# Score maxima of an attention kernel: from full-array products to 32-row strips, with the mask in 64-row strips

### What is the reference?

```python
def layer0(x, ctx, mask):                     # 4 x 1024 x 256, 4 x 64 x 256
    q, k, v = heads(x @ Wq.T + bq), heads(ctx @ Wk.T + bk), heads(ctx @ Wv.T + bv)
    score = where(mask, -inf, einsum('bhqd,bhkd->bhqk', q, k) / 4)
    o = merge(softmax(score) @ v) @ Wo.T + bo
    return layer_norm(x + o) * gamma + beta

def layer1(q_in, ctx):
    # the same with its own weights, and a causal mask (query >= key)
    a = layer_norm(merge(softmax(scores) @ V) + q_in) * ln_g + ln_b
    return gelu(a @ W1.T + b1) @ W2.T + b2 + a
```

### What was edited?

A head has 16 rows. The products for the maxima now take 32 rows (two heads) at a time as their contraction, and 2 heads x 64 keys = 128 columns, so that `kb_hi` shrinks to two heads wide. One block (128 tokens) has eight such products in place of two. They are in two groups g: strips 0 and 1 of the rows into the two banks of `psS`, strips 2 and 3 into those of `psA`. The bank alternates from product to product. The mask is put there first, by products of 64 rows by 256 columns, one per bank; in layer 0 the mask rows are now held twice, in both halves of the partitions. The reduction of a group reads both banks. Since `psA` also holds the projected queries, group 1 of the first block waits for `q_lo_ready`. Twelve instead of 17 small products run at the start, the memset of half of `mask_raw` goes, and later small products that keep the engine at work go to `psP` instead of `psA`.

```diff
-    part("tile")[MROW:] = np.tile(np.eye(KEYS), (1, HC))
-    part("head")[:] = r[:, None] // DH == np.arange(HC)[None]
+    part("tile")[:] = np.tile(np.eye(KEYS), (2, 4))
+    part("head")[:] = r[:, None] // DH % 2 == np.arange(2)[None]
...
-        kb_hi = [sb(f"kb{l}_hi", [P, KC, HC * KEYS], F32R) for l in range(2)]
+        kb_hi = [sb(f"kb{l}_hi", [P, KC, 2 * KEYS], F32R) for l in range(2)]
...
+        def max_bank(g):
+            return psS if g == 0 else psA
...
-                sp.dma_start(mask_raw[MROW:, :], src).then_inc(loaded["mask"], 16)
+                for rows in (slice(0, MROW), slice(MROW, P)):
+                    sp.dma_start(mask_raw[rows, :], src).then_inc(loaded["mask"], 16)
...
-            hold_clock(psS[:, 0, :], 17)
+            hold_clock(psS[:, 0, :], 12)
...
-                for c in range(KC):
+                for g in range(2):
+                    bank = max_bank(g)
                     if i > 0:
-                        wait(pe, mx_ready[l], t.count(SUB * KC, KC * (i - 1) + c + 1))
-                    last = pe.matmul(psS[:, c, :], q_hi[l][:, c, tok], kb_hi[l][:, c, :], start=True, stop=not masked)
+                        wait(pe, mx_ready[l], t.count(SUB * 2, 2 * (i - 1) + g + 1))
+                    elif g == 1:
+                        wait(pe, q_lo_ready[l], t.count(KC, KC))
                     if masked:
-                        last = pe.matmul(psS[:, c, :], nm[:, tok], tile_id[:], start=False, stop=True)
+                        for b in range(2):
+                            rows = slice(MROW * b, MROW * (b + 1)) if l == 0 else slice(MROW, P)
+                            pe.matmul(bank[:, b, 0:4 * KEYS], nm[rows, tok], tile_id[rows, :], start=True, stop=False)
+                    for c in range(KC):
+                        for b in range(2):
+                            rows = slice(QROW * (2 * g + b), QROW * (2 * g + b + 1))
+                            last = pe.matmul(bank[:, b, 2 * KEYS * c:2 * KEYS * (c + 1)], q_hi[l][rows, c, tok], kb_hi[l][rows, c, :],
+                                             start=not masked, stop=not masked or c == KC - 1)
                     last.then_inc(sn_ready[l], 1)
...
-                        wait(pe, q_lo_ready[0], tx.count(KC, KC))
-                        hold_clock(psA[:, 0, :], 3)
+                        hold_clock(psP[:, 0, :], 3)
...
-            dve.memset(mask_raw[0:MROW, :], 0).then_inc(set_up, 1)
...
-                for c in range(KC):
+                for g in range(2):
                     if t is not None:
-                        wait(dve, sn_ready[l], t.count(SUB * KC, KC * i + c + 1))
-                        dve.tensor_reduce(mx[l][:, i, c * HC:(c + 1) * HC], psS[:, c, :].rearrange("p (h k) -> p h k", k=KEYS),
+                        wait(dve, sn_ready[l], t.count(SUB * 2, 2 * i + g + 1))
+                        dve.tensor_reduce(mx[l][:, i, :].rearrange("p (c r h) -> p r c h", c=KC, h=2)[:, 2 * g:2 * (g + 1)],
+                                          max_bank(g)[:, :, 0:4 * KEYS].rearrange("p b (c h k) -> p b c h k", c=KC, k=KEYS),
                                           AXX, ALU.max).then_inc(mx_ready[l], 1)
...
-                    pool.tensor_tensor(kb_hi[l][:, c, :].rearrange("p (h s) -> p h s", h=HC),
-                                       src.unsqueeze(1).to_broadcast([P, HC, KEYS]),
-                                       head[:].unsqueeze(2).to_broadcast([P, HC, KEYS]), ALU.mult).then_inc(kb_ready[l], 1)
+                    pool.tensor_tensor(kb_hi[l][:, c, :].rearrange("p (h s) -> p h s", h=2),
+                                       src.unsqueeze(1).to_broadcast([P, 2, KEYS]),
+                                       head[:].unsqueeze(2).to_broadcast([P, 2, KEYS]), ALU.mult).then_inc(kb_ready[l], 1)
```

More of the change, by code:

```diff
@@ L66 @@
 CCOL, at = {}, 0
-for _n, _w in (("ident", P), ("select", PAIRS * P), ("tile", HC * KEYS),
-               ("head", HC), ("half", 2 * DH), ("causal", KEYS)):
+for _n, _w in (("ident", P), ("select", PAIRS * P), ("tile", 4 * KEYS),
+               ("head", 2), ("half", 2 * DH), ("causal", KEYS)):
     CCOL[_n] = (at, _w)
@@ L197, in build @@
         ones = sb("ones", [P, P], F32R)
-        head, half = sb("head", [P, HC]), sb("half", [P, 2 * DH])
+        head, half = sb("head", [P, 2]), sb("half", [P, 2 * DH])
         select = sb("select", [P, PAIRS, P], F32R)
-        tile_id = sb("tile_id", [P, HC * KEYS], F32R)
+        tile_id = sb("tile_id", [P, 4 * KEYS], F32R)
         vec = sb("vec", [P, NVEC])
@@ L593, in scores_max @@
                 nm = nm0 if l == 0 else nm1
-                for c in range(KC):
+                for g in range(2):
+                    bank = max_bank(g)
                     if i > 0:
-                        wait(pe, mx_ready[l], t.count(SUB * KC, KC * (i - 1) + c + 1))
-                    last = pe.matmul(psS[:, c, :], q_hi[l][:, c, tok], kb_hi[l][:, c, :], start=True, stop=not masked)
+                        wait(pe, mx_ready[l], t.count(SUB * 2, 2 * (i - 1) + g + 1))
+                    elif g == 1:
+                        wait(pe, q_lo_ready[l], t.count(KC, KC))
                     if masked:
-                        last = pe.matmul(psS[:, c, :], nm[:, tok], tile_id[:], start=False, stop=True)
+                        for b in range(2):
[6 more added lines that the diff above has]
+                                             start=not masked, stop=not masked or c == KC - 1)
                     last.then_inc(sn_ready[l], 1)
             def turn_max(l, t, tx, ty):
-                wait(pe, mx_ready[l], t.count(SUB * KC, SUB * KC))
+                wait(pe, mx_ready[l], t.count(SUB * 2, SUB * 2))
                 if l == 0 and ty is None:
@@ L932, in _ @@
             keys_hi(0, psF)
-            act.wait_ge(set_up, 3)
+            act.wait_ge(set_up, 2)
             def weights_q1():
@@ L1403, in mask_rows @@
             def mask_rows(t):
-                wait_alone(pool, gpsimd_passed, (loaded["mask"], t.count(16, 16)), (st_ready[0], t.count(PAIRS, 0)))
+                wait_alone(pool, gpsimd_passed, (loaded["mask"], t.count(32, 32)), (st_ready[0], t.count(PAIRS, 0)))
                 pool.tensor_scalar(nm0[:], mask_raw[:], -BIG, 0.0, ALU.mult, ALU.add).then_inc(mask_ready, 1)
@@ L1439, in _ @@
             constant("tile", tile_id[:])
-            pool.wait_ge(set_up, 3)
+            pool.wait_ge(set_up, 2)
             mask_rows(Tile(0, 0))
```

### What did one profiled run look like?

The page is one execution under the profiler, slowest core; times in us unless marked ns, Lnnn a source line. Parts: engine busy times, 40 slices in busy tenths (PEclk is TensorE's granted clock), DMA queues, the critical chain, the costliest instruction groups (busy, mean ns, idle before and its releaser), DMA issues.

```text
span 525.3 us, 7145 instructions
## 1 busy us (share of the span) xinstructions
PE 496.8 (95%) x2318; PEld 337.0 (64%) x2318; DVE 331.2 (63%) x461; ACT 301.6 (57%) x459; POOL 203.8 (39%) x160
## 2 busy tenths in 40 slices
PE   8799698978999999999999999999999999899997
PEld 7556356655767677675767686667676776426776
DVE  4648756486748773887568764977487748834211
ACT  2166251627883687448863887278836884347580
POOL 6207003630563337611843076505633351005462
PEclk9999895989999999999999999999999999959999
DMA  8952614060505350343116240615051500600011
GB/s 259 231 181 52 167 36 103 0 163 0 121 3 125 95 124 15 83 122 83 41 41 158 62 96 0 162 40 120 3 127 49 121 4 0 158 4 0 1 41 40
DMA packets 36511, 42.40 MB, mean 81 GB/s; under 512 B 15634, under 2 KB 19348, under 8 KB 36484
## 3 DMA queue, kind: packets, MB, share of 16 engines
q1 hardware_dynamic: 34788, 41.07, 30.9%
q10 hardware_dynamic: 1696, 1.00, 0.8%
HBM read 11.41 MB, written 5.24 MB: 32 GB/s over the span
## 4 chain that ended last, share of the span: by engine, by line
PE 75%; DVE 6%; POOL 5%; ACT 5%; issue 4%; SPq 3%; DMA 1%; POOLq 0%; DVEq 0%; ACTq 0%
PE psP L468 9%; PE psP L470 8%; PE psP L469 8%; PE psS L630 6%; PE psS L597 5%; PE psA L475 4%; PE psA L477 4%; PE psA L476 4%; PE psF L742 3%; PE psF L646 3%; PE psS L634 3%; PE psP L646 3%; PE psF L649 3%; PE psP L649 2%; SPq L369 2%
## 5 line engine op out<-in xcount | busy, mean ns | idle before, releaser
L1479 POOL TENSOR_TENSOR h_lo<-h_f,h_hi 128x512 fp32r<-128x512 f32 x64 | 86.4, 1365 | 167.8 <-ACT h_hi L976 167.5
L1232 DVE TENSOR_REDUCE mx<-psS 128x8 f32<-128x512 f32 x128 | 82.4, 685 | 23.8 <-PE psS L597 12.9
L995 ACT ACTIVATE probs<-psS 128x512 f32<-128x512 f32 x128 | 70.3, 594 | 44.4 <-PE psS L634 18.3
L597 PE MATMUL psS<-kb_hi,q_hi 128*128 128x512 f32 x128 | 55.9, 471 | 4.0 <-DVE mx L1232 2.0
L630 PE MATMUL psS<-qs,ks 128*128 128x512 f32 x120 | 50.7, 438 | 5.7 <-DMA qs<-q_lo 5.3
L468 PE MATMUL psP<-n_hi,w_hi 128*128 128x512 f32 x128 | 52.4, 409 | 1.1 <-DVE n_lo L1272 0.6
L970 ACT ACTIVATE h_f<-psP,b1f 128x512 f32<-128x512 f32 x64 | 44.0, 687 | 12.9 <-PE psP L470 8.9
L469 PE MATMUL psP<-n_lo,w_hi 128*128 128x512 f32 x128 | 50.2, 392 | 0.0
L470 PE MATMUL psP<-n_hi,w_lo 128*128 128x512 f32 x128 | 50.1, 392 | 0.0
L630 PEld LDWEIGHTS psS<-qs,ks 128*128 128x128 f32 x120 | 23.1, 192 | 28.4 <-issue 12.4
L468 PE MATMUL psP<-h_hi,w_hi 128*128 128x512 f32 x96 | 40.8, 425 | 0.0
(11 more groups left out here) (171 smaller groups left out, 1063.9 us busy)
## 6 DMA issues: line engine op xcount, KB each, us to landing
qs<-q_hi SPq DMA_DIRECT2D x128, 128.0 KB, 2.4
qs<-q_lo SPq DMA_DIRECT2D x64, 128.0 KB, 2.4
x_raw<-in_xT SPq DMA_DIRECT2D x8, 512.0 KB, 4.2
outT<-res SPq DMA_DIRECT2D x16, 256.0 KB, 2.1
raw_w<-in_w1T SPq DMA_DIRECT2D x1, 1024.0 KB, 7.0
raw_w<-in_w2T SPq DMA_DIRECT2D x1, 1024.0 KB, 9.5
ks<-kt_hi_scratch SPq DMA_DIRECT2D x28, 32.0 KB, 2.0
raw_wq<-in_wqT SPq DMA_DIRECT2D x2, 256.0 KB, 4.5
```

The costliest lines, as they stand in the source:

```text
L597: last = pe.matmul(psS[:, c, :], q_hi[l][:, c, tok], kb_hi[l][:, c, :], start=True, stop=not masked)
L995: act.activation(probs[:, p % NPB, :], psS[:, p % 2, :], ACT.Exp, scale=SCALE).then_inc(pr_ready[l], 1)
L1232: dve.tensor_reduce(mx[l][:, i, c * HC:(c + 1) * HC], psS[:, c, :].rearrange("p (h k) -> p h k", k=KEYS), AXX, ALU.max).then_inc(mx_ready[ ...
L1479: pool.tensor_tensor(h_lo[:, g, :], h_f[:, g % NHF, :], f(h_hi[:, g, :]), ALU.subtract).then_inc(h_lo_ready, 1)
```

### How fast was the old version?

| | before |
|---|---|
| time, median of 3 | 525.11 us |
| profiled execution, its time / its span | 527.35 / 525.3 us |
| TensorE matmul busy (PE) | 496.8 us, 95% of the span |
| VectorE (DVE) / ScalarE (ACT) / GpSimd (POOL) | 331.2 / 301.6 / 203.8 us |
| chain that ended last, share by engine | PE 75%, DVE 6%, POOL 5%, ACT 5% |
| mean granted TensorE clock | 0.968 of full speed |

### What happened to the run time?

New time over old: 1.0419, so slower.

The kernel became slower: 551.01 us in the median of 4 runs (545.4 to 558.6) against 524.52 us (523.25 to 526.98). The ratio to the kernel before is 1.0419, with an interval of 1.0382 to 1.0456, about 22 us. It is formed from the runs of 545.4 and 548.31 us alone, because the other two (553.72, which is the profiled one, and 558.6 us) were in a slower state, with a mean granted clock of 0.941 and 0.933 against 0.959 and 0.956. The span of the profiled execution is 551.8 us.

The account below looks back on a forecast made before the run. TensorE, busy for 95% of the span, was taken as the bound. From 524.52 us, masked blocks add 20 us, unmasked 5, a reserve a few, and GpSimd gives back about 1: 551 us expected, range 530 to 577.

Parts of the forecast that it names:

- The price of a change: TensorE's products in scores_max: each change of height between products costs about 0.20 us, five changes in a masked block 1.0 us.
- That row strips overlap: TensorE's products in scores_max: strips run side by side, in pairs, so a masked block has 0.24 us of scores.
- The blocks: scores_max on TensorE: a masked block goes from 0.92 to 1.47 us, an unmasked one from 0.46 to 0.64.
- The sum of the forecast: scores_max on TensorE: 36 masked blocks add 20 us at 0.55 each, 28 unmasked ones 5 us at 0.18.
- The reserve for badly overlapping strips: scores_max: up to 0.4 us more per block if strips overlap less well; a few us are in the middle value.
- GpSimd's term: Key blocks at the start: less GpSimd work on them gives back about 1 us.
- the step that a block's cost goes nearly straight into the time: scores_max: TensorE, idle only 4.0 us ahead of the maxima's products, passes a block's cost nearly straight into the time.
- The other side, about 508 us: scores_max: height changes between row strips are free, TensorE saves 22 us, VectorE's maxima return some; faster had chance 0.14.
- the other suspect: scores_max: short products may cost more than their columns, up to 0.4 us more per block; no chance of its own.

### Why was the prediction right?

**The direction and its cause.** The kernel became about 22 us slower (ratio 1.0419) mainly because TensorE's products for the row maxima now change between 128, 64 and 32 rows, and each change of height costs 0.19 to 0.24 us. That is what was forecast: the narrower products save columns on TensorE, and the changes of height cost more than that. Two edits isolate it. With nothing changed in the old kernel but the mask product, cut from 128 to 64 rows (same columns, count and banks, four changes of height in each block of 128 tokens that has a mask), the time was 553.6 us against 524.5. With the new products only reordered, masks first, so that a masked block has three changes and not five, the ratio to the kernel before fell from 1.0419 to 1.0158, about 14 us (532.6 us in the median).

**The price of a change, forecast 0.20 us.** It was read from two products of 96 and 16 rows in the last tile, 0.42 us apart where their columns need 0.23. It held for 128 to 64 rows (0.19 us in the run with the mask alone). In the new blocks, which go through 128, 64 and 32 rows, it is 0.23 us on average once the columns are taken off. The traces show where it goes: between products of one height the next load of weights starts with the product ahead, and at a change of height it is recorded only at its own product's start, which leaves 0.18 to 0.19 us of load unhidden, the size of the delay. The Trainium skill says, in "TensorEngine Tiling (Array Packing)", section "Key Properties", that "Changing tiling mode (not just tile) drains the TensorE"; the traces agree with a stop at each change, at about 0.2 us each, but don't separate the drain from the load, and strips of one height followed each other within 0.01 us.

**That row strips overlap** was read from eight products in column strips of full height, so it was carried over from another kind of strip. It held: strips of 32 rows started within 0.01 us of each other.

**The blocks.** Forecast: 0.92 to 1.47 us for a masked block, 0.46 to 0.64 for an unmasked one. Measured: 1.57 in layer 0, 1.80 in layer 1, where both mask products lie in the same 64 rows and follow each other, and 0.58 unmasked, where all four strips ran at once and not in pairs. The sum of the forecast, 36 x 0.55 + 28 x 0.18 = 25 us, becomes 32 x 0.65 + 4 x 0.88 + 28 x 0.13 = 28 us. The reserve for badly overlapping strips was not needed in unmasked blocks: eight products in four strips took 0.38 us.

**What gives time back, forecast about 1 us from GpSimd at the start.** GpSimd's term had about the right size in the wrong place. What was mis-sized is the step that a block's cost goes nearly straight into the time: of the 28 us of the blocks 22 arrived. In the middle of the pipeline two tiles became 5.4 us longer, not the 7.0 of their blocks. There GpSimd's smaller key blocks (`kb_hi` from 2.49 to 1.21 us) give back 0.6 us, since the sum `zsum` queues behind them and TensorE waited 0.43 us for it; 0.5 are waits for maxima that are gone, and 0.5 was not found. The trace before has two such waits in the middle (0.43 and 0.42 us), so GpSimd's part is about 1 of the 6 us, an estimate. Most of the rest is time that TensorE would have waited anyway: its idle time over the profiled executions fell from 28.5 to 22.9 us, and its waits for the transfer of `qs`, all within the first 67 us, from 5.3 to 1.5. They fell to 1.4 us too where only the mask product was cut, with a granted clock of 1.00 from 15 to 30 us, so it is not the lower clock alone.

**The number.** The forecast of 551 us and the median of 551.01 us agree better than the terms do, and that is luck. The ratio of 1.0419 puts the kernel near 546 us. Two of the four executions had a mean granted clock of 0.941 and 0.933, against 0.956 and 0.959 in the others, and lift the median. The forecast had no term for the clock. The 22 us are not free of it either: the kernel before had 0.968 in its profiled execution and 0.971 to 0.977 in seven others. What the clock costs is seen at the start, where half a masked block took 1.13 us at a granted 0.51, against 0.68 at 1.00. An upper bound for the clock's share, estimated from spans times mean clocks (522.5 x 0.974 = 509 against 545 x 0.958 = 522 us), leaves 13 us at full clock, so up to 9 of the 22 us may be the clock's. The split was not measured; the 0.65 us of a masked block and the 5.4 us of a pair were read where the clock was 1.00.

**The other side, about 508 us**, needed changes of height to be free. They aren't.

**Short products** were the other suspect. With all products of the new kernel at 128 rows, so that no height changes and nothing overlaps, the kernel took 544.7 us: eight products of 128 columns cost 0.91 us there, 0.58 in strips. So they are dear at full height, and in strips the overlap more than pays for them, even with two changes of height.

**What stays open** is why the clock falls in more of the early stretches in some executions. Restoring the five small products at the start left it at 0.51 from 15 to 30 us and the time at 550.8 us; reordering the first tile alone gave 550.4 us.

### What carries over to other kernels?

Count the changes of height in TensorE's order of products before cutting a product into strips: two of them cost 0.4 us, nearly half of the 0.92 us that a masked block took before. A change of width costs too: in the kernel before, the first product on 32 columns of the array started 0.41 us behind a full one, and not 0.23. Strips pay where many products of one height stand together: put all of one height first, then all of the other, and give both groups their banks ahead of time. In this kernel that order still took 1.0 to 2.2% longer than the full-height products. A new, thinner stage also has to be held against the engine that drains it: with the masks first TensorE's waits for VectorE's maxima, ahead of their transposes, rose from 3.4 to 7.0 us.

### What did the runs show of the hardware?

- A change of height costs about as much as a load of weights: a product of 64 rows by 512 columns between two of 128 rows follows 0.42 us behind the last, and one of 128 rows 0.23. The load, 0.18 to 0.19 us, then starts with its own product and not with the one ahead.
- A full-height product of 128 columns costs 0.11 us, not the 0.06 of a quarter of 512 columns. The Trainium skill gives, in "TensorEngine Tiling (Array Packing)", section "Instruction Overhead", about 60 cycles of overhead for each product. By that page, if they are added to the columns, it is an estimated 0.053 + 0.025 = 0.08 us at 2.4 GHz; the trace has 0.11, and the measurement decides.
- Four row strips in four different banks do run at once: eight products of 32 rows by 128 columns took 0.38 us, with entry and exit 0.58, where eight at full height took 0.91.
- Two products of 64 rows by 256 columns took 0.31 us in different row halves, and 0.43 in the same half, though they write different banks; both are counted from the first mask product to the first product of 32 rows.
